# Row maxima of an eight-batch transformer kernel moved to two PSUM banks of their own, and spread anew over the stages

### Which function is being tuned?

```python
# L0: ada-RMSNorm -> attention (16 heads of 16) -> ada-RMSNorm -> SwiGLU (hidden 1024)
attn = softmax(scale * einsum('bnqd,bnkd->bnqk', q, k), axis=-1)
o    = einsum('bnqk,bnkd->bnqd', attn, v) @ W_o.T
x    = x + a_alpha * o
x    = x + f_alpha * (silu(h @ gate_w.T) * (h @ hidden_w.T) @ out_w.T + out_b)
# L1: RMSNorm -> GEGLU (2 x 1024) with quantized activations and weights, + x
# L2: bottleneck whose weights come from a hypernetwork, + x
# L3: layer norm, + tanh of a conditioning product
```

### Which lines change?

- The units have banks 6 and 7 alone (`maxima_bank`), but for the first 16 of the first batch. The attention's scores keep two bank pairs, 0 and 4, and the first scores of a step are issued one step earlier.
- Beside the feed-forwards the units take 14 turns in the SwiGLU and 8 in the GEGLU (12 and 6 before). What remains is taken in the attention, three turns after each of steps 2 to 7 until none is left.
- Steps 8 to 15 have no units. The next batch's first norm stands beside steps 2 to 7 (steps 8 to 15 before). The first half of the next queries and keys is made in steps 8 to 10 and the second half at the attention's end; nothing of them is left in the norm before the GEGLU or in the GEGLU. The halves have buffers of their own (`QT0`, `QT1`).
- Half of the attention's output is turned early, after step 11 (`out_first`), and the next input is loaded later (`load_next`).

```diff
-LEAD = 8
-ROWS_AT = {5: 2, 9: 3}
+LEAD = 16
-def attention_banks():      # ring = itertools.cycle((0, 4, 6))
+def maxima_bank(n, u):
+    return 2 * (u % 4) if n == 0 and u < LEAD else 6
...
 def batch_order
-    take(attn, LEAD - 2)
     nn = f["norm_next"](n) if more else idle(0)
-    alternate(8, (attn, 1), (nn, 1))
+    take(nn, 1)
+    alternate(6, (attn, 1), (mx, 3 if b else 4), (nn, 1))
+    run(mx)
     run(nn)
+    take(attn, 1)
     take(qk0, 1)
     take(attn, 1)
+    take(qk0, 2)
+    take(attn, 1)
+    run(qk0)
+    if more:
+        f["load_next"](n)
+    take(attn, 2)
+    f["out_first"](b)
+    take(attn, 3)
+    take(qk1, 1)
+    take(attn, 1)
     f["table"](ACT.Silu)
-    take(qk0, 1)
+    take(qk1, 1)
     take(attn, 1)
     take(fin, 1)
     take(nv, 1)
...
-    take(ffn, 5)
-    alternate(2 * FC - 4, (ffn, 1), (lead, 1), (ffn, 1))
+    take(ffn, 1)
+    alternate(2 * FC - 2, (ffn, 1), (mx, 1), (ffn, 1))
...
-    take(qk1, 2)
...
     l1 = f["geglu"](b)
-    take(qk1, 1)
-    take(l1, 2)
-    run(qk1)
-    alternate(2, (l1, 2), (lead, 1))
-    alternate(4, (l1, 2), (lead, 1))
-    take(l1, 2)
+    alternate(2 * TT, (l1, 1), (mx, 1), (l1, 1))
...
 TensorE
-            def maxima(b, pair, t, k):
+            def unit(b, pair, t, k):
                 bank(k)
                 bank(k + 1)
...
+            def maxima(n):
+                for u, (pair, t) in enumerate(units):
+                    if t == 0 and pair % (PAIRS // 2) == 0:
+                        pe.wait_ge(*stacks_loaded[pair // (PAIRS // 2)].at(n))
+                    unit(n, pair, t, maxima_bank(n, u))
+                    yield
+                    if u and u % (GP * TT) == 0:
+                        rows_turned(n, u // (GP * TT) - 1, 6)
                         yield
                 yield
-                rows_turned(n, LEAD // G - 1, banks[0])
+                rows_turned(n, NG - 1, 6)
                 yield
...
                 for step in steps:
-                    scores(step, 0)
-                    if some:
-                        maxima(b, *next(later), some[0])
                     scores(step, 1)
                     if step:
                         products(step - 1)
-                    if kc == 2 and g:
+                    if step + 1 < HEADS:
+                        scores(step + 1, 0)
+                    if kc == G - 1 and g:
                         group_turned(g - 1, 2)
-                    if step in ROWS_AT:
-                        rows_turned(b, ROWS_AT[step], 2)
-                    if some:
-                        maxima(b, *next(later), some[1])
                     yield
...
+            def out_first(b):
+                out_turned(b, 0, 2)
```

More of the change, by code:

```diff
@@ L94, in idle @@
         yield
-def attention_banks():
[L100 to L110, removed]
+def maxima_bank(n, u):
+    return 2 * (u % 4) if n == 0 and u < LEAD else 6
 def fp32_terms(high, low, w_high, w_low):
@@ L123, in first_batch_order, with batch_order @@
     f["load_weights"]()
-    run(f["qk_next"](0, 1, (2, 3)))
+    run(f["qk_next"](0, 1, (0, 1)))
     run(f["v_next"](0, (4, 5)))
     f["rows"]()
-    lead = f["maxima_lead"](0, (0, 2, 4, 6))
+    mx = f["maxima"](0)
     for n in range(5):
         f["split_weight"](n)
-        take(lead, 4)
-    run(lead)
+        take(mx, 3)
+    take(mx, LEAD - 14)
     f["quantize_down"]()
-def batch_order(f, b, tail):
+    return mx
+def batch_order(f, b, tail, mx):
     n = b + 1
@@ L167, in batch_order @@
     take(na, 1)
-    run(qk0)
+    run(qk1)
     take(fin, 1)
@@ L198, in batch_order @@
     l1 = f["geglu"](b)
-    take(qk1, 1)
-    take(l1, 2)
-    run(qk1)
-    alternate(2, (l1, 2), (lead, 1))
-    alternate(4, (l1, 2), (lead, 1))
-    take(l1, 2)
+    alternate(2 * TT, (l1, 1), (mx, 1), (l1, 1))
     take(hyp, 1)
-    run(lead)
     take(l1, 1)
-    return l1
+    return l1, mx
 def last_order(f):
@@ L294, in cond_seq @@
             Gl = sb("Gl", [P, KC, T], F32R, s)
[L295 removed]
+            QT1 = sb("QT1", [P, 2, 2, T], F32R, s)
         with ExitStack() as s:
@@ L310, in cond_seq @@
             OTl = sb("OTl", [P, KC, T], F32R, s)
+        with ExitStack() as s:
+            sb("below_QT0", [P, 4 * T], F32, s)
+            QT0 = sb("QT0", [P, 2, 2, T], F32R, s)
         with ExitStack() as s:
@@ L337, in cond_seq @@
         rstd = each("rstd", [P, 2, TT])
+        QT = (QT0, QT1)
         cond2 = HO[:, 0:B]
@@ L401, in cond_seq @@
         qk_summed = signal("qk_summed", halves)
-        qt_high = signal("qt_high", halves)
+        qt_high = [signal(f"qt_high_{h}", range(2)) for h in range(2)]
         qt_low = signal("qt_low", halves)
@@ L425, in cond_seq @@
         ot_turned = signal("ot_turned", range(KC))
-        ot_high = signal("ot_high", range(KC))
+        ot_high = [signal(f"ot_high_{c}") for c in range(KC)]
         ot_low = signal("ot_low", range(KC))
@@ L619, in scores @@
                     g, kc = divmod(step, G)
-                    pair, k = GP * g + i, BANKS[step][0][i]
+                    pair, k = GP * g + i, 4 * i
                     if kc == 0 and i == 0:
@@ L652, in group_turned @@
                     free[k] = on_made.at(b, g)
-                later = iter(units[LEAD // 2 * TT:])
                 for step in steps:
                     g, kc = divmod(step, G)
-                    some = BANKS[step][1]
                     if step == 0:
-                        pe.wait_ge(*stacks_loaded[1].at(b))
                         if b == 0:
                             pe.wait_ge(*ones_stored.at(0))
-                    scores(step, 0)
-                    if some:
-                        maxima(b, *next(later), some[0])
+                        scores(0, 0)
                     scores(step, 1)
@@ L676, in attention, with out_turned @@
                 yield
-                group_turned(NG - 1, 6)
+                group_turned(NG - 1, 2)
                 yield
-            def attn_out(b):
[L681 to L688, removed]
+            def out_turned(b, c, k):
+                pe.wait_ge(*on_made.at(b, 2 * c + 1))
+                bank(k)
+                for t in range(TT):
+                    tr = pe.transpose(psum[:, k, t * P:(t + 1) * P], ON[:, t, c * P:(c + 1) * P], ident[:, :])
+                tr.then_inc(*ot_turned.up(b, c))
+                free[k] = ot_low.at(b, c)
+            def out_first(b):
+                out_turned(b, 0, 2)
+            def attn_out(b):
+                out_turned(b, 1, 3)
                 yield
@@ L886, in tensor @@
             f = dict(constants=constants, norm=norm, norm_next=norm_next, split_qkv=split_qkv, qk_next=qk_next,
-                     load_weights=lambda: None, v_next=v_next, rows=lambda: None, maxima_lead=maxima_lead,
+                     load_weights=lambda: None, v_next=v_next, rows=lambda: None, maxima=maxima,
+                     load_next=lambda n: None, out_first=out_first,
                      split_weight=lambda n: None, quantize_down=quantize_down, loads=lambda b: None,
@@ L890, in tensor @@
                      table=lambda func: None, out_bias=lambda b: None, change=change, l2l3=l2l3)
-            first_batch_order(f)
+            mx = first_batch_order(f)
             tail = idle(0)
             for b in range(B):
-                tail = batch_order(f, b, tail)
+                tail, mx = batch_order(f, b, tail, mx)
             run(tail)
@@ L939, in qk_next @@
                 yield
+                if half == 0:
+                    yield from idle(3)
+                    return
+                if n:
+                    act.wait_ge(*mixed.at(n - 1, HEADS - 1))
                 for wq in range(2):
-                    if half or n:
-                        act.wait_ge(*qk_stored[wq].at(*((n, 0) if half else (n - 1, 1))))
                     act.wait_ge(*qk_summed.at(n, (half, wq)))
-                    act.activation(QT[:, wq, 0, :], psum[:, banks[wq], :], ACT.Copy).then_inc(*qt_high.up(n, (half, wq)))
+                    act.activation(QT1[:, wq, 0, :], psum[:, banks[wq], :], ACT.Copy).then_inc(*qt_high[1].up(n, wq))
                     yield
@@ L969, in rows_made_, with maxima @@
                 act.activation(MR[:, :], psum[0:2 * G, k, :], ACT.Copy).then_inc(*max_rows.up(b, g))
[L971 to L975, removed]
+            def maxima(n):
+                for u in range(len(units)):
+                    yield
+                    if u and u % (GP * TT) == 0:
+                        rows_made_(n, u // (GP * TT) - 1, 6)
                         yield
                 yield
-                rows_made_(n, LEAD // G - 1, banks[0])
+                rows_made_(n, NG - 1, 6)
                 yield
@@ L987, in exps @@
                         act.wait_ge(*(q_made.at(b - 1, t) if i == 0 else down_done.at(b - 1, t)))
-                    k = BANKS[step][0][i]
+                    k = 4 * i
                     act.wait_ge(*scored.at(b, (step, 2 * i + 1)))
@@ L1005, in attn_out @@
```

(73 more changed lines are left out.)

28 lines of the change are left out of this document (13 added, 15 removed).

### What did one profiled run look like?

One profiled execution on the slowest core, in us unless ns is written; L12 is line 12 of the kernel. 1 busy time (PEld: TensorE's weight loads), 2 busy tenths in 40 slices (PEclk: granted clock), 3 DMA queues, 4 the chain that ended last, 5 costly groups with the idle time before them and its releaser, 6 DMA issues.

```text
span 1415.0 us, 17939 instructions
## 1 busy us (share of the span) xinstructions
PE 1134.1 (80%) x6538; PEld 738.6 (52%) x6538; DVE 892.4 (63%) x1535; ACT 637.8 (45%) x841; POOL 164.7 (12%) x233
## 2 busy tenths in 40 slices
PE   5348899789978988889888997898889988786552
PEld 4113666357634765376635663476437652674441
DVE  3565576566756675667666676667656764444897
ACT  1327225652466236732565246624663367334220
POOL 1610100010000100010001000100001000100455
PEclk9559999899999998999999999999999999997765
DMA  3940414121420432141323042134304221012421
GB/s 85 261 123 2 92 35 77 72 59 34 109 74 24 69 87 55 42 91 35 77 72 76 17 108 74 30 63 97 85 3 92 61 59 50 17 34 71 148 65 61
DMA packets 57845, 98.56 MB, mean 70 GB/s; under 512 B 9208, under 2 KB 27928, under 8 KB 57504
## 3 DMA queue, kind: packets, MB, share of 16 engines
q1 hardware_dynamic: 56000, 90.08, 25.8%
q0 software_dynamic: 1760, 7.34, 1.8%
HBM read 69.51 MB, written 27.30 MB: 68 GB/s over the span
## 4 chain that ended last, share of the span: by engine, by line
PE 57%; DVE 21%; ACT 8%; DMA 7%; issue 4%; SPq 2%; POOL 0%; POOLq 0%; ACTq 0%; DVEq 0%
PE psum L640 8%; PE psum L741 8%; PE psum L798 7%; PE psum L718 6%; PE psum L598 6%; DVE NM L1255 5%; DMA qk_parts<-QT 5%; PE psum L749 4%; PE psum L628 4%; ACT PR L990 4%; PE psum L804 3%; PE psum L526 2%; PE psum L558 2%; PE psum L783 2%; DVE y L1470 2%
## 5 line engine op out<-in xcount | busy, mean ns | idle before, releaser
L1255 DVE TENSOR_REDUCE NM<-psum 128x2 f32<-128x1024 f32 x256 | 306.9, 1219 | 149.5 <-PE psum L598 149.5
L990 ACT ACTIVATE PR<-psum 128x1024 f32<-128x1024 f32 x256 | 251.4, 1024 | 111.0 <-PE psum L628 87.7
L598 PE MATMUL psum<-KS,QS 48*128 48x512 f32 x512 | 132.2, 513 | 38.2 <-DMA KS<-qk_parts 19.4
L640 PE MATMUL psum<-PR,VA 128*32 128x512 f32 x1024 | 145.5, 642 | 6.6 <-ACT PR L990 6.1
L628 PE MATMUL psum<-QS,KS 50*128 50x512 f32 x512 | 112.0, 469 | 47.1 <-DVE NM L1255 40.3
L598 PEld LDWEIGHTS psum<-KS,QS 48*128 48x128 f32 x512 | 54.2, 203 | 124.3 <-issue 41.1
L1024 ACT ACTIVATE SG<-psum 128x512 f32<-128x512 f32 x64 | 38.1, 595 | 160.8 <-PE psum L749 160.8
L798 PE MATMUL psum<-WUP_high,Hh 128*128 128x512 f32 x256 | 109.3, 427 | 0.0
L798 PE MATMUL psum<-WUP_low,Hh 128*128 128x512 f32 x256 | 103.5, 404 | 0.0
L628 PEld LDWEIGHTS psum<-QS,KS 50*128 50x128 f32 x512 | 49.9, 198 | 98.1 <-DVE NM L1255 66.0
L1561 POOL CAST NMp<-NM 128x16 fp32r<-128x16 f32 x32 | 10.5, 329 | 724.5 <-DVE NM L1255 724.5
(11 more groups left out here) (191 smaller groups left out, 2337.3 us busy)
## 6 DMA issues: line engine op xcount, KB each, us to landing
qk_parts<-QT SPq DMA_DIRECT2D x32, 512.0 KB, 5.0
HW<-in_hyper SPq DMA_DIRECT2D x32, 512.0 KB, 3.8
QS<-qk_parts SPq DMA_DIRECT2D x96, 128.0 KB, 4.3
KS<-qk_parts SPq DMA_DIRECT2D x96, 128.0 KB, 4.1
XA<-in_x SPq DMA_DIRECT2D x8, 512.0 KB, 5.1
X<-in_x SPq DMA_DIRECT2D x8, 512.0 KB, 4.1
mid<-X SPq DMA_DIRECT2D x8, 512.0 KB, 2.7
x<-mid SPq DMA_DIRECT2D x8, 512.0 KB, 5.5
```

What stands on the lines that cost most here:

```text
L598: pe.matmul(psum[:, k + e, :], QS[rows, pair, t * P:(t + 1) * P], KS[rows, pair, :], start=True, stop=True, tile_position=(HALF * e, 0)).t ...
L640: mm = pe.matmul(psum[32 * j:32 * j + 32, 3, :], VA[:, kc, G * g + j, :], PR[:, kc % 2, j, :], start=kc == 0, stop=kc == TT - 1, tile_posi ...
L990: act.activation(PR[:, step % 2, 2 * i:2 * i + 2, :], psum[:, k:k + 2, :], ACT.Exp, scale=SOFTMAX_SCALE).then_inc(*exped.up(b, (step, i)))
L1255: dve.tensor_reduce(NM[:, g, t, 2 * i:2 * i + 2], psum[:, k:k + 2, :], AX.X, ALU.max, negate=True).then_inc(*max_reduced.up(b, (pair, t)))
```

### How long did it take before?

| | profiled execution before |
|---|---|
| its own time / span of the profile | 1416.79 us / 1415.0 us |
| TensorE matmul (PE) busy | 1134.1 us, 80% |
| VectorE (DVE) busy | 892.4 us, 63% |
| ScalarE (ACT) busy | 637.8 us, 45% |
| GpSimd (POOL) busy | 164.7 us, 12% |
| chain that ended last | PE 57%, DVE 21%, ACT 8%, DMA 7%, issue 4% |
| units' matmuls, L598 | 512, 132.2 us busy |
| units' reductions, L1255 | 256, 306.9 us busy, 1219 ns each |
| exponentials, L990 | 256, 251.4 us busy, 1024 ns each |
| mean granted TensorE clock | 0.913 |

### What was expected?

Waits for reductions on one bank pair, with TensorE in order, were to bound attention steps 0 to 7: 37 us against 27. With smaller terms, net 7 to 9 us a batch, some 60 in eight: 1478 us, 1435 to 1515.

### What happened to the run time?

Change in run time: +15.9%.

The changed kernel took 1635.68 us (median of four runs, 1633.53 to 1636.29) against 1415.31 us for the kernel before in the same comparison: a ratio of 1.159, 95% interval 1.150 to 1.168. The profiled execution took 1636.29 us, its span is 1634.1 us, and its mean granted TensorE clock is 0.824.

A forecast was written before the change was run, and what follows sets the result against it.

The forecast's parts named there:

- the forecast's sum: Per batch: 10 us lost in attention steps 0 to 7, adjusted for later steps, output and GEGLU; net 7 to 9 us.
- the five turns, 31 us: Attention, steps 0 to 7: the twelve units that stay take five turns of three, 6.2 us each, 31 us a batch.
- the cost of a turn at full clock: Attention: a turn of three units is 1.95 + 3 x 0.47 + 2 x 1.39 = 6.2 us.
- The forecast's range: Whole kernel: 1435 to 1515 us in 8 cases of 10, around 1478 us.
- the steps that the units left: Attention steps 0 to 7: 37 us against 27 before, 10 us lost in each batch.
- three bare steps: Attention, steps 0 to 7: three steps without units, 2.1 us each, set by two exponentials of about 1 us.
- 8 x 3.36 = 27: Kernel before, attention steps 0 to 7: eight steps of 3.36 us, two units passing in each.
- steps 7 to 15: Later attention, forecast for steps 8 to 15: norm's transposes leave, -2.4 us; first half of next queries and keys adds 3.2.
- 1 to 2 us less a batch: GEGLU: without the query stores it was to save 1 to 2 us a batch.
- the single bank pair: Attention units: matmuls can't start before the last reduction has ended, 1.87 us a unit.

### Why was the prediction right in direction and far too small?

Forecast were 1478 us, 60 us slower; measured were 1636 us, 220 us slower. In the terms of the forecast's sum, 7 to 9 us a batch: the fifth batch got 25.5 us longer. The step that failed is the price of the five turns, 31 us, worked out at full clock: the slow clock adds 8 us in the turns and 3 behind them, and the sum had no term for it. Another 5 to 6 us are the GEGLU, which was to get shorter and got longer.

**The main cause.** The attention now takes its units in five turns: in each, a step's own scores and products and then up to three maxima units in a row on one PSUM bank pair, so that the second and the third wait for the reduction of the one before them (1.24 us), and TensorE, which takes its work in order, has nothing else to do. The waits cost their own length, and the granted clock falls to 1.2 GHz in most of the turns, so that the matmuls in and behind them last longer. With only an eighth of the keys reduced in those units, and every matmul kept, the five turns of the fifth batch went from 37.1 to 20.8 us, their clock from 0.63 to 1.00, and the kernel (one run) from 1636 to 1494.5 us: 141 of the 220 us. Of what the span lost in this, 75 us are TensorE's busy time, for the same 6538 matmuls, and 67 its idle time; so the slow clock and the waits themselves have about equal parts.

**Right: the cost of a turn at full clock.** The forecast built a turn of three units from one step's work and two open waits, 6.2 us (its terms add up to 6.14). The first turn of the fifth batch ran at a clock of 1.00 and took 5.83.

**Wrong: five turns for 31 us.** That sum held TensorE at full clock throughout. The five turns took 37.1 us in that batch, and 36 to 41 in the six others behind the first batch. The third turn, with the same matmuls and waits as the first, took 8.02 us at a clock of 0.50. TensorE was idle for 2.86 us in the first and 2.85 in the third, and busy for 2.97 and 5.17: the whole difference of 2.2 us is the clock. An estimate from these two rows is 7 to 9 us a batch for the clock in the turns alone; the run with short reductions, busy 15.8 us in the five turns instead of 23.7, gives 8. Before it fell, TensorE had stood idle twice for 1.4 us in the first turn. The Trainium skill, "TensorE: Matmul & The Clock Gate", section "A second HAM failure mode: psum-queue depth-cycling", tells of a kernel whose cycling through PSUM leaves TensorE idle for short times between groups of matmuls, and whose clock swings between half and full for it; this trace agrees, with 1.00 and 0.50 in turns that start 13.7 us apart. The forecast's range had no room for a falling clock. No run changed the clock alone: filling the two open waits of a turn with repeated score matmuls left its clock at 0.64 and the turns at 38 us.

**Right only in sum: the steps that the units left.** The forecast set 37 us (five turns and three bare steps) against 8 x 3.36 = 27 before, a loss of 10 in steps 0 to 7. From the first scores up to the second ones of step 8 they took 32.9 us before and 51.2 after in the fifth batch, a loss of 18.3; without the 8 of the slow clock in the turns that is the 10 of the forecast, but by luck, since its parts are off. Five turns of three are fifteen units, and only twelve stay: three of the five turns hold three. And steps 0 and 1 are no bare steps: the GEGLU's tail sets them in both kernels (12.6 us before, 10.5 after).

**Wrong in size: steps 7 to 15.** Forecast was about 1 us more (3.2 for the first half of the queries and keys, 2.4 back from the norm's transposes). They went from 22.4 to 27.8 us. At a clock of 1.00, with the short reductions, they took 24.8: about 2.4 us are left for the moved work, and 3 for the slow clock that the turns left behind (0.88 in the stretch).

**Wrong in sign: the GEGLU.** Forecast were 1 to 2 us less a batch for the query stores that left it; it got 5.2 longer, and 4.1 in the fifth batch. These lines show its end on TensorE, in the kernel before (start us, us, instruction, idle us before it and what ended it):

```profile
699.08 0.62 PE L774 MATMUL psum<-ident,Q 128*128 128x128 bf16 x8
699.63 0.64 PE L828 MATMUL psum<-HW,hyper_lhs 128*32 128x256 f32 x8
700.88 1.05 PE L783 MATMUL psum<-WDN,QT 128*128 128x256 bf16 x8 [0.61 <-ACT QT L1043]
```

And in the changed kernel, with two lines of VectorE at the same time behind the dots:

```profile
990.62 0.62 PE L770 MATMUL psum<-ident,Q 128*128 128x128 bf16 x8
994.05 1.08 PE L824 MATMUL psum<-HW,hyper_lhs 128*32 128x256 f32 x8 [2.81 <-DVE HV L1373]
995.07 1.89 PE L779 MATMUL psum<-WDN,QT 128*128 128x256 bf16 x8
...
992.10 1.22 DVE L1258 TENSOR_REDUCE NM<-psum 128x2 f32<-128x1024 f32 x1
993.23 0.68 DVE L1373 TENSOR_TENSOR HV<-HV,psum 128x512 f32<-128x512 f32 x1
```

The units now run to the GEGLU's last half tile, and a reduction of 1.22 us stands in VectorE's order ahead of the last product, for which TensorE waits 2.81 us; the two groups behind it take 1.08 and 1.89 us against 0.64 and 1.05, at a granted clock of 0.50. With the hypernetwork's matmuls put back in bank 6 the wait was 2.19 us, for the last unit's own reduction, and the kernel took 1630.6 us. That the late units are the GEGLU's loss is read from these rows; a GEGLU without its last units wasn't run.

**The bank pair, the number and the order.** The forecast laid the loss on the single bank pair and on three units behind one step's work. The bank pair by itself is small: the kernel before with its units held to one pair, two a step and with scores and products between them, took 1446.0 us, 1.027 times its time. Fewer units a turn hardly help by themselves: at most two in a row over seven steps, instead of three over five, took 1606.5 us, with turns of 5.5 us at a clock of 0.66. The order helps more: with the products and the next scores moved between the three units, and nothing else, the kernel took 1563.4 us, because TensorE's idle time in the five turns fell from 13.3 to 6.7 us; the clock stayed at 0.57. Neither alone brought the clock back; two a step with work between them, in the kernel before, had 0.92 in steps 2 to 6. The Trainium skill, "Perfetto Trace Analysis", section "Matmuls", says that independent groups of matmuls should rotate through PSUM banks, so that emptying one overlaps the next group; these runs agree (three pairs in rotation, 18.0 us for ten units with their steps; one pair, 37.1 for twelve), and add that with two units a step other work placed between the groups replaces most of the rotation (21.1 us for ten), while with three a step it does not (31.8 for twelve).

**Open.** What brings the clock back in such a stretch, since half the idle time did not; what keeps the attention 6 us above the kernel before when the reductions are short (59.0 against 52.8); and the GEGLU's 36 us, explained from rows only.

### What carries over to other kernels?

Count a wait on an in-order engine by what stands between its two ends in that engine's own program: work ahead of the row covers only the first wait. Where a tuned stage holds TensorE at full clock, price any new idle time twice, once for its length and once for the same matmuls at half clock, read from a stretch of the same trace that has both levels. Before units are moved to a stage that "has room" by its busy shares, look at the order of the engine that ends them: at the GEGLU's end one reduction of 1.2 us stands ahead of the product that TensorE waits for, and by the rows two groups of matmuls at half clock follow that wait.

### What did the runs show of the hardware that was not expected?

More busy time in a stretch did not bring the clock back: with repeated matmuls in the waits TensorE was busy 31.3 of 38.3 us in the turns and its clock was 0.64, while the kernel before, busy 13.4 of 18.4 us in its steps 2 to 6, held 1.00. Part of that busy time is the slow clock itself, since each matmul then lasts longer. Half of the idle time gone did not bring it back either: in its five turns the changed kernel's TensorE was idle for 13.3 us at a clock of 0.63, with the repeated matmuls for 6.9 at 0.64, and with work between the units for 6.7 at 0.57. With short reductions it was idle for 5.0, and the clock was 1.00.
